# Layer 1 of a two-layer graph attention: exponentials kept in PSUM, low halves of the weights made on GpSimd

## The edit

In layer 1 ScalarE writes the exponentials back into the score buffer S in PSUM, in place, and the mask reads S and writes wts. So the scores of step i now wait for the mask of step i-2 (wts_ready) where step i-2 is one of layer 1, no longer for its nonlinearity (scores_free); the wait for a free wts buffer (products of step i-5) moves in layer 1 from ScalarE to the mask on VectorE. The 12 "low" operations of the f16 steps of layer 1 (18, 19, 21 to 30) move from VectorE to GpSimd, at new beats, behind GpSimd's own operations of those beats in its fixed order.

```diff
--- before.py
+++ after.py
@@ -110,6 +110,7 @@
     inv_y=[222, 222, 238, 266, 266, 297, 297, 300],
     rstd_1=[230, 271],
     len_1=[221, 270],
+    low=[272, 273, 274, 275, 276, 298, 301, 302, 303, 304, 305, 306],
 )
 
 DMA_AT = dict(
@@ -246,7 +247,7 @@
          x_keys_low,
          q0_len, q0_f, q0_hi, q0_turned, q0_ready, q0_lo, x_z, values_ready, half_done,
          y_hi, yT_hi, y_ss, y_ss_max, y_lo, yT_lo, y_scale,
-         scores_ready, scores_free, exp_ready, wts_ready, lo_ready, products_done,
+         scores_ready, scores_free, exp_ready, wts_ready, lo_ready, pool_lo_ready, products_done,
          att_ready, sum_ready, att_turned, att_T_ready, proj_ready, x1_ready, s1_stats, s1_mv, s1_var,
          s1_rstd, c1_ready, s1_ss, s1_ss_max, s1_len, q1_f, q1_hi, q1_lo, q1_turned,
          half_ready, base_ready, out_sum, res_ready, stored) = [one(n) for n in """
@@ -255,7 +256,7 @@
             x_keys_low
             q0_len q0_f q0_hi q0_turned q0_ready q0_lo x_z values_ready half_done
             y_hi yT_hi y_ss y_ss_max y_lo yT_lo y_scale
-            scores_ready scores_free exp_ready wts_ready lo_ready products_done
+            scores_ready scores_free exp_ready wts_ready lo_ready pool_lo_ready products_done
             att_ready sum_ready att_turned att_T_ready proj_ready x1_ready s1_stats s1_mv s1_var
             s1_rstd c1_ready s1_ss s1_ss_max s1_len q1_f q1_hi q1_lo q1_turned
             half_ready base_ready out_sum res_ready stored""".split()]
@@ -268,7 +269,10 @@
         vgroup = lambda g: slice(v16.index(g) * GT, (v16.index(g) + 1) * GT)
         kcols = lambda g: slice(k16.index(g) * GC, (k16.index(g) + 1) * GC)
 
-        low_done = lambda i: (wts_ready, i + 1) if is32(i) else (lo_ready, sum(not is32(k) for k in range(i + 1)))
+        by_pool = lambda i: steps[i][0] == 1 and not is32(i)
+        low_done = lambda i: ((wts_ready, i + 1) if is32(i) else
+                              (pool_lo_ready, sum(by_pool(k) for k in range(i + 1))) if by_pool(i) else
+                              (lo_ready, sum(not is32(k) and not by_pool(k) for k in range(i + 1))))
         group = lambda g: slice(g * GT, (g + 1) * GT)
         cols = lambda g: slice(g * GC, (g + 1) * GC)
         half = lambda h: slice(h * HALF, (h + 1) * HALF)
@@ -386,7 +390,7 @@
                 layer, t0, n, u0, un = steps[i]
                 g = t0 // GT
                 if i >= 2:
-                    pe.wait_ge(scores_free, i - 1)
+                    pe.wait_ge(*((wts_ready, i - 1) if steps[i - 2][0] else (scores_free, i - 1)))
                 if layer == 0:
                     pe.wait_ge(x_keys_ready, g + 1)
                     pe.wait_ge(q0_ready, 1)
@@ -574,7 +578,7 @@
             def weights(i):
                 layer, t0, n, u0, un = steps[i]
                 act.wait_ge(scores_ready, i + 1)
-                if i >= SLOTS:
+                if i >= SLOTS and layer == 0:
                     act.wait_ge(products_done, i - SLOTS + 1)
                 w = un * P
                 e = wts[i % SLOTS]
@@ -589,7 +593,7 @@
                     act.wait_ge(y_scale, t0 // GT + 1)
                     for j in range(n):
                         c = slice(j * w, (j + 1) * w)
-                        last = nc.scalar.activation(e[:, c], S[i % 2][:, c], ACT.Exp,
+                        last = nc.scalar.activation(S[i % 2][:, c], S[i % 2][:, c], ACT.Exp,
                                                     scale=key_scale[1][:, t0 + j:t0 + j + 1])
                     last.then_inc(scores_free, 1)
 
@@ -794,8 +798,10 @@
                     dve.wait_ge(exp_ready, i + 1)
                 else:
                     dve.wait_ge(scores_free, i + 1)
+                    dve.wait_ge(products_done, i - SLOTS + 1)
                 w = wts[i % SLOTS][:, :].rearrange("p (t q) -> p t q", t=n)
-                nc.vector.tensor_tensor(w, adj[:, t0:t0 + n, u0 * P:(u0 + un) * P], w, ALU.mult).then_inc(wts_ready, 1)
+                e = S[i % 2][:, :].rearrange("p (t q) -> p t q", t=n) if layer else w
+                nc.vector.tensor_tensor(w, adj[:, t0:t0 + n, u0 * P:(u0 + un) * P], e, ALU.mult).then_inc(wts_ready, 1)
 
             def low(i):
 
@@ -940,7 +946,8 @@
                 for g in due(VECTOR_AT["low_yv"], beat):
                     low_yv(g)
                 for i in due(VECTOR_AT["low"], beat):
-                    low(i)
+                    if not by_pool(i):
+                        low(i)
                 for h in due(VECTOR_AT["sum_1"], beat):
                     sum_1(h)
                 for h in due(VECTOR_AT["residual"], beat):
@@ -1008,7 +1015,16 @@
                 pool.wait_ge(s1_ss_max, h + 1)
                 inverse_root(q_len[:, 1, half(h)], ss1[:, half(h)], s1_len)
 
+            def low(i):
+
+                pool.wait_ge(wts_ready, i + 1)
+                w = wts[i % SLOTS][:, :]
+                hi = w.bitcast(BF16).rearrange("p (c two) -> p two c", two=2)[:, 1, :]
+                nc.gpsimd.tensor_tensor(wts_lo[i % SLOTS][:, :], w, hi, ALU.subtract).then_inc(pool_lo_ready, 1)
+
             for beat in BEATS:
+                for n in due(POOL_AT["low"], beat):
+                    low([i for i in range(NS) if by_pool(i)][n])
                 for g in due(POOL_AT["rstd_x"], beat):
                     rstd_x(g)
                 for g in due(POOL_AT["inv_x"], beat):
```

## The computation

```python
h = relu(layernorm(x));  x = x + L0(h, adj, W, bias, b)
h = relu(layernorm(x));  x = x + L1(h, y, adj)          # x: 4096x128, adj: 4096x4096 of 0 and 1

def L0(x, adj, W, bias, b):
    n = norm(x, axis=-1, keepdims=True)
    A = tanh(x @ x.T / (n @ n.T) * b / 8) * 8
    A = exp(A) * adj
    A = A / sum(A, axis=-1, keepdims=True)
    return (A @ x) @ W.T + bias

def L1(x, y, adj):
    cos = l2norm(x) @ l2norm(y).T
    P = softmax(cos + (1 - adj) * -1e10, axis=-1)
    return 0.5 * (P @ y) + 0.5 * x
```

## Where the time went without the edit

| | us |
|---|---|
| median of 3 runs | 127.82 |
| lowest, highest | 126.66, 128.78 |
| span of the profiled execution, slowest core (7) | 126.6 |
| spans of the 8 cores in it | 122.2 to 126.6 |
| busy in it: PE, DVE, ACT, POOL | 107.9, 113.7, 92.3, 55.1 |

### One profiled run, no edit

How to read it: one execution, slowest core, us unless ns; L and a number is a source line. 1 busy time by engine, 2 the same in 40 slices (tenths; PEclk the granted TensorE clock), 3 DMA queues, 4 the chain that set the end, 5 groups by cost and what they waited for, 6 DMA issues and landing times.

```text
span 126.6 us, 3480 instructions; the slowest of 8 cores (122.2 to 126.6 us)
## 1 busy us (share of the span) xinstructions
PE 107.9 (85%) x1062; PEld 89.3 (71%) x1062; DVE 113.7 (90%) x330; ACT 92.3 (73%) x215; POOL 55.1 (44%) x42
## 2 busy tenths in 40 slices
PE   0143898999999999997994699899999999999990
PEld 0122362577999989896884589699998778668990
DVE  0888999997999999999979994899999999999962
ACT  2210949999999999999699957899997493455200
POOL 5047155198264320000004993069399999130000
PEclk9999999999999999999999559999999999999999
DMA  4689989999783029999403002000000000000002
GB/s 86 157 228 340 318 253 322 318 311 337 211 289 96 5 73 256 258 209 294 164 4 85 0 5 83 0 3 0 8 0 0 5 0 0 5 0 0 5 0 83
DMA packets 10965, 15.22 MB, mean 120 GB/s; under 512 B 579, under 2 KB 8900, under 8 KB 9924
## 3 DMA queue, kind: packets, MB, share of 16 engines
q1 hardware_dynamic: 10512, 14.62, 39.7%
q10 hardware_dynamic: 436, 0.39, 0.9%
HBM read 14.75 MB, written 0.26 MB: 119 GB/s over the span
## 4 chain that ended last, share of the span: by engine, by line
PE 64%; DMA 11%; SPq 8%; ACT 5%; issue 5%; DVE 4%; DVEq 0%; ACTq 0%
PE O L450 14%; PE S L407 9%; PE S L417 7%; PE S L418 7%; PE S L419 7%; DMA y_T<-yT 6%; SPq L304 6%; PE O L455 6%; PE O L459 5%; PE O L457 5%; DMA rows<-x_keys 5%; ACT wts L585 2%; ACT wts L599 2%; PE T L344 2%; DVE wts L798 1%
## 5 line engine op out<-in xcount | busy, mean ns | idle before, releaser
L798 DVE TENSOR_TENSOR wts<-adj,wts 128x1024 f32<-128x1024 f32 x32 | 39.0, 1218 | 1.4 <-ACT wts L599 1.1
L455 PE MATMUL O<-vals,wts 128*128 128x129 f16 x176 | 32.0, 226 | 1.9 <-DVE wts_lo L805 1.9
L989 POOL TENSOR_TENSOR key_scale<-sq_len,neg_half 128x4 f32<-128x4 f32 x8 | 28.0, 3507 | 9.7 <-DVE sq_len L775 9.7
L459 PE MATMUL O<-vals,wts_lo 128*128 128x129 f16 x176 | 32.1, 225 | 0.0
L592 ACT ACTIVATE wts<-S,key_scale 128x256 f32<-128x256 f32 (+1 forms) x52 | 23.3, 537 | 12.1 <-PE O L459 5.5
L457 PE MATMUL O<-vals,wts 128*128 128x128 f16 x176 | 32.0, 223 | 0.0
L417 PE MATMUL S<-q_T,keys 128*128 128x256 f16 (+1 forms) x92 | 26.8, 292 | 0.2
L419 PE MATMUL S<-q_T,keys 128*128 128x256 f16 (+1 forms) x92 | 26.8, 291 | 0.0
L418 PE MATMUL S<-q_T,keys 128*128 128x256 f16 (+1 forms) x92 | 26.8, 291 | 0.0
L805 DVE TENSOR_TENSOR wts_lo<-wts 128x1024 f16<-128x1024 f32 x22 | 26.5, 1218 | 0.2
L585 ACT ACTIVATE wts<-S,key_scale 128x256 f32<-128x256 f32 (+1 forms) x52 | 24.3, 604 | 0.0
(11 more groups left out here) (85 smaller groups left out, 149.7 us busy)
## 6 DMA issues: line engine op xcount, KB each, us to landing
adj<-adjT SPq DMA_DIRECT2D x8, 1024.0 KB, 12.7
y_T<-yT SPq DMA_DIRECT2D x8, 256.0 KB, 6.5
rows<-y_keys SPq DMA_DIRECT2D x8, 256.0 KB, 8.8
rows<-x_keys SPq DMA_DIRECT2D x7, 256.0 KB, 5.7
out<-x_res ACTq DMA_DIRECT2D x2, 128.0 KB, 1.8
x_res<-x_own SPq DMA_DIRECT2D x1, 128.0 KB, 2.3
x_res<-x_own ACTq DMA_DIRECT2D x1, 128.0 KB, 2.5
w_T<-WT SPq DMA_DIRECT2D x1, 64.0 KB, 5.3
```

The source lines that it names most:

```text
L455: nc.tensor.matmul(o, hi[:, c], v[:, 0, 0:D + 1], start=first and j == 0 and u % HALF == 0, stop=False, skip_group_check=True)
L459: last = nc.tensor.matmul(o, lo[:, c], v[:, 0, 0:D + 1], start=False, stop=final and j == n - 1, skip_group_check=True)
L798: nc.vector.tensor_tensor(w, adj[:, t0:t0 + n, u0 * P:(u0 + un) * P], w, ALU.mult).then_inc(wts_ready, 1)
L989: nc.gpsimd.tensor_tensor(out_, in_, neg_half[:, 0:in_.shape[1]], ALU.pow).then_inc(ready, 1)
```

## Timing with the edit

Change in run time: +9.9%.

The change made the kernel slower: 140.12 us median (140.01 to 142.84 in 3 runs) against 127.82 before. The ratio is 1.0987, 95% interval 1.0929 to 1.1046, so about 12.6 us were lost. The ratios in this document leave out runs that fell in a slower state of the chip, so they differ a little from the quotient of the medians. The profiled execution spans 138.5 us on its slowest core (0), and 135.4 to 138.5 us over the 8 cores.

What follows compares the result with a forecast made beforehand. The prediction took TensorE to bound layer 1. It summed 127.8 + 4.0 (mask wait) + 3.1 (GpSimd) + 0.5 (clock and contention) = 135.4, then took 134.5 us since lows may overlap better; range 130.5 to 139.0.

Steps and rivals of the forecast that it cites:

- clock and contention: VectorE operations with two SBUF inputs and GpSimd may wait for each other, and a gap may cost granted clock: 0.5 us together.
- TensorE as the limit: In layer 1 TensorE is busy 39.30 of 40 us, so taking 12 lows of 1.2 us each from VectorE frees nothing.
- The wait of the scores of step 19: In layer 1 these scores need step 17's mask, which stands behind the layer norm, so TensorE idles some 4.0 us.
- GpSimd's pace: At the end of layer 1, six lows of 2.3 us each behind key_scale of group 7 add about 3.1 us.

## Review

### Why the prediction was right in direction and too low in size

The prediction was 134.5 us, with 130.5 to 139.0 as its range. Its sum was 127.8, plus 4.0 for one wait of TensorE, 3.1 for GpSimd at the end and 0.5 for clock and contention. The kernel took 140.12 us (ratio 1.0987, 1.0929 to 1.1046), above the range. The trace of after has 9.0 us of such waits in place of 4.0, none of the 3.1, and 3.4 us of lost clock.

**The main cause.** With the exponentials kept in PSUM, a score buffer comes free only when the mask has read it, no longer when the exponentials are made. There are two such buffers, and TensorE, which had been busy for 39.30 of 40 us, then waited 9.0 us for masks. With this wait put alone into the kernel before, all data left where it was, the kernel took 141.83 us against 127.63 (ratio 1.1092). With the exponentials in PSUM but the low halves left on VectorE it took 140.42 us. So the longer hold is enough for the whole loss, and neither PSUM accesses nor lows on GpSimd are needed for it.

**TensorE as the limit: right.** The prediction took VectorE's lows to be off the path, and that held. VectorE's busy time fell by 11.2 us and the kernel was slower. With the exponentials in PSUM it took 140.42 us with the lows on VectorE and 140.12 with them on GpSimd, the same within the noise.

**The wait of the scores of step 19: the mechanism right, the match to 0.1 us in part luck.** It forecast 4.0 us, because the mask of step 17 stands behind the layer norm of the second half; the trace of after has 4.07 us. The forecast took the mask's end in the trace before (85.9 us) less the start of these scores there (81.9) and left out the handover from VectorE to TensorE, which took 0.57 us. Against that, the mask ended at 84.91, 1.0 us earlier, while the scores could have started at 81.41, 0.5 us earlier.

**The step that failed: one wait was counted where there were five.** The prediction priced the new dependence where it was easiest to see and took the rest of the stream as merely shifted. It had TensorE lose some 4.0 us at the scores of step 19 and nothing more to the masks. The scores of steps 21, 22, 25 and 30 waited another 0.9, 2.3, 1.0 and 0.7 us, 4.9 us in all. Two kinds are among them.

- The pace of the loop. From the end of one step's scores until its buffer is free again it now takes 3.7 us at step 23: 1.54 us of exponentials, 1.22 us of mask and 0.9 us of handovers. TensorE's order has products and scores of one other step in between at steps 25 and 30, where two scores follow each other: 2.7 us. The difference, 1.0 us, is the measured wait of step 25 (1.01 us); at step 30 it was 0.7. This could have been worked out from the durations before.
- The echo of the first wait. The late scores of step 19 made the scores of step 20 and the turning of the second half of the queries late; VectorE's fixed order has the low half of those queries ahead of the mask of step 19, and ScalarE's has their high half ahead of the exponentials of step 20. VectorE sat idle for 5.5 us before that low half, and the scores of step 21 waited 0.9 us for the mask of step 19. The wait of step 22 has one cause more. The exponentials of step 20 ended at 93.83 us and TensorE was free for the scores of step 22 at 96.10, but the mask of step 20 started at 96.64: VectorE's order has the maximum of a key group (sq_len) and a values half ahead of it. That maximum waited 1.06 us for ScalarE's squares, and then took 1.00 us where it took 0.16 elsewhere in this trace (at 118.40). It ended at 96.12 us, just behind a low of GpSimd (96.09), which apparently held it. With the lows on VectorE it took 0.17 us, and the wait of step 22 was 1.68 us in place of 2.32. The profile of after, VectorE's timeline with that low of GpSimd:

```profile
86.35 0.69 DVE L789 TENSOR_TENSOR vals<-rows,vals 128x512 f16<-128x512 f32 x1
92.50 0.42 DVE L881 TENSOR_TENSOR q_T<-T,q_T 128x256 f16<-128x256 f32 x1 [5.47 <-ACT q_T L617]
92.85 1.21 DVE L804 TENSOR_TENSOR wts<-adj,S 128x1024 f32<-128x1024 f32 x1
...
94.20 1.89 POOL L1023 TENSOR_TENSOR wts_lo<-wts 128x1024 f16<-128x1024 f32 x1 [5.42 <-DVE wts L804]
...
95.12 1.00 DVE L779 TENSOR_SCALAR sq_len<-sq_len 128x4 f32<-128x4 f32 x1 [1.06 <-ACT squares_y L574]
96.04 0.68 DVE L789 TENSOR_TENSOR vals<-rows,vals 128x512 f16<-128x512 f32 x1
96.64 2.55 DVE L804 TENSOR_TENSOR wts<-adj,S 128x1024 f32<-128x1024 f32 x2
```

Such waits move rather than vanish. With the mask of step 17 ahead of the layer norm, the 4.07 us became 1.11 at step 19 and 2.56 at step 20, and the kernel still took 139.33 us. With the exponentials of the first four steps back in SBUF it took 133.6 to 135.9 us, with a new wait of 3.34 us at step 22.

**The clock: named, but sized at 0.5 us with contention.** TensorE's granted clock fell behind the gaps, to 0.79 between 84 and 92 us and 0.63 between 100 and 104; with the 0.97 between 92 and 100, 3.4 us of full speed were missing. Of the contention between VectorE and GpSimd, the other part of that term, the trace has the 0.8 us by which the operation above was stretched; it is within the 9.0 us of waits. With the two longest gaps filled by idle matmuls, which add no useful work, the ratio fell from 1.0987 to 1.0754, about 3 us.

**GpSimd's pace: wrong here, 3.1 us forecast and none measured.** The forecast had the last low end at 127.3 us with TensorE ready for its product at 124.2. A low took 1.89 us where nothing beside it disturbed it, against the estimate of 2.3. The order of GpSimd was as forecast, the last six lows standing behind key_scale of group 7: they ran from 119.68 to 131.28 us, later than forecast too. But TensorE was later still by its own waits and its clock: it reached the last f16 product at about 131.9 us, and no product waited for a low. So one error hid part of the others: the waits were 5.0 us above their term, clock and contention 2.9 above theirs, and GpSimd 3.1 below, 4.8 in all, where the measured time is 4.7 above the sum of 135.4. The rows of GpSimd after:

```profile
118.71 1.01 POOL L996 TENSOR_TENSOR key_scale<-sq_len,neg_half 128x4 f32<-128x4 f32 x1 [5.42 <-DVE sq_len L779]
119.68 11.60 POOL L1023 TENSOR_TENSOR wts_lo<-wts 128x1024 f16<-128x1024 f32 x6
```

The mechanism itself exists. With the lows on GpSimd and the exponentials in SBUF as before, the kernel took 135.46 us (ratio 1.0590), products waited 5.6 us for GpSimd's lows and the exponentials of one step 3.8 us for its key_scale. So both halves of the change cost, and the costs don't add: about 14 us for the longer hold of the buffers, 7.6 for the lows on GpSimd alone, 12.3 for the change. Two things go together there. TensorE, late by its own waits, no longer meets the lows; and with the exponentials in PSUM the masks stayed at 1217 ns each, where with both operands in SBUF they rose to 1823 ns beside GpSimd's lows. How much each is worth wasn't measured.

What stays open: whether the change would gain with TensorE's and VectorE's orders made anew for it. That wasn't tried.

### What to carry to other kernels

Before an operand is kept longer in a buffer that the limiting engine refills, write down the new time from full to free (each stage, and 0.15 to 0.6 us for each handover) and set it against that engine's work between the two uses, for every place in its fixed order, not for one: here 3.7 us against 2.7. Then take the earliest long wait and follow it through the orders of the other engines, for it comes back later as further waits and as lost clock; here the first wait of 4.1 us was a third of the loss, and moving its mask forward won back about 1%. Work taken off an engine that isn't the limit buys nothing against this.

### What the runs showed of the hardware

- A VectorE multiplication of 128 x 1024 f32 with one operand in PSUM took 1217 ns, with both in SBUF 1218 ns in the kernel before; beside GpSimd's lows the first stayed at 1217 and the second rose to 1823 ns on average.
- ScalarE's exponentials were slightly shorter with PSUM as their output, 499 against 537 ns on average over the same 52 instructions.
- A GpSimd tensor_tensor of 128 x 1024 (f32 less bf16, written as f16) took 1.89 us alone. The Trainium skill, page "GPSIMD Engine Reference", section "3.1 Elementwise — side-by-side cycle accounting", has 4497 ns for an f32 add of 2048 elements, and half of that, an estimate of 2.25 us, is 19% above what was measured here; the measurement decides.
- Two short VectorE operations with one operand in SBUF (tensor_scalar of 128 x 4 and 128 x 2) took 1.00 and 0.73 us in the trace of after, where such operations took 0.16 us elsewhere. Both ended within 0.03 us of the end of a GpSimd low that ran beside them (96.12 against 96.09 us, 131.31 against 131.28).
- TensorE's granted clock fell behind idle times of 4.1 us: in the kernel with the wait alone it was 0.50 between 84 and 88 us, the lower level of 1.2 GHz, right behind such a gap. In the change it fell to 0.63 between 100 and 104 us as well, after gaps of 0.9 and 2.3 us, and stayed at 1.00 behind a gap of 1.0 us at 107.88.
